# Moving one chunk's normalisation, and the issue of loads, inside the start of a fused attention and feed-forward kernel

## The diff under test

In group 0, the fifth row chunk (index 4) is loaded on an earlier signal (piece 0 of V's weights, not piece 1), and VectorE measures and normalises it ahead of the first three decays of V and the first two state updates, not after them; ScalarE computes its root before the third chunk's K is passed. TensorE turns it before the fourth chunk's V projection, not after. In the steps of the own chunks, GpSimd issues the weight loads (from the second step on) after the wait for the previous chunk's turned K and Q, and ScalarE issues the row loads after K's second half is passed, from the second step on also after that wait.

```diff
--- before.py
+++ after.py
@@ -380,7 +380,7 @@
             if n == 3:
                 e.wait_ge(s("wk_landed2"), 16)
             if n == 4:
-                e.wait_ge(s("wv_landed1"), 16)
+                e.wait_ge(s("wv_landed0"), 16)
             src = xa_h if n < 8 else x_h
             e.dma_start(out=xland[row_buffer(n)][:, :], in_=src.ap()[n % 8 * 128:(n % 8 + 1) * 128, :]
                         ).then_inc(s(f"x_landed{row_buffer(n)}"), 16)
@@ -524,7 +524,8 @@
             for m in range(8):
                 if m >= 2:
                     carry(g, 8 + m - 2)
-                load_next(g, 8 + m)
+                if m == 0:
+                    load_next(g, 8)
                 e.wait_ge(s("state_mm"), 15 * g + 8 + m - 1)
                 if m >= 2:
                     e.wait_ge(s("qk_placed"), 32 * (8 * g + m - 1))
@@ -533,6 +534,8 @@
                     carry(g, 7)
                 if 8 * g + m:
                     e.wait_ge(s("qk_placed"), 32 * (8 * g + m))
+                if m:
+                    load_next(g, 8 + m)
                 rotate(turn_own(g, m, 1), own(g, m, 2), qtok)
         carry(3, 14)
         for mi in range(64):
@@ -656,11 +659,9 @@
                     attend(8 * g - 1)
                 if p:
                     add_to_state(g, p - 1)
-                if g == 0 and p > 3:
+                if g == 0:
                     turn_normed("ln1", p + 1, xn[(p + 1) % 2])
                 project(ahead(g, p, 1), lambda k: xlna[:, of_chunk(k, p)], WV[g], "wv_landed" if p == 0 else None, 16 * (g + 1))
-                if g == 0 and p == 3:
-                    turn_normed("ln1", 4, xn[0])
                 if g and p == 0:
                     score(8 * g - 1)
             for m in range(8):
@@ -848,9 +849,9 @@
         pass_part(ahead(0, 1, 0), ktok[1])
         root("ln1", 3)
         place_normed("ln1", 3, xlna, 3)
+        root("ln1", 4)
         e.wait_ge(s("state_mm"), 1)
         pass_part(ahead(0, 2, 0), ktok[0])
-        root("ln1", 4)
         for g in range(4):
             for p in range(0 if g else 3, 8):
                 if p >= 2:
@@ -868,12 +869,14 @@
                     root("ln1", p + 2)
             for m in range(8):
                 i = 8 * g + m
-                if g == 0 and m < 5:
-                    load_x(11 + m)
                 e.wait_ge(s("state_mm"), 15 * g + 8 + m - 1)
                 if m >= 2:
                     e.wait_ge(s("qk_placed"), 32 * (i - 1))
                 pass_part(own(g, m, 0), ktok[m % 2])
+                if g == 0 and 1 <= m < 5:
+                    e.wait_ge(s("qk_placed"), 32 * m)
+                if g == 0 and m < 5:
+                    load_x(11 + m)
                 if g == 3 and m == 7:
                     load_x_again(0)
                 copy_v(own(g, m, 1), i)
@@ -1029,13 +1032,13 @@
         measure_x(3)
         norm_x(3)
         rotary_products(turn_ahead(0, 2), ahead(0, 2, 0), cosp, sinp, 2)
+        measure_x(4)
+        norm_x(4)
         decay_v_ahead(0, 0)
         decay_v_ahead(0, 1)
         update_state(0, 0)
         decay_v_ahead(0, 2)
         update_state(0, 1)
-        measure_x(4)
-        norm_x(4)
         for g in range(4):
             for p in range(0 if g else 3, 8):
                 if g == 0:
```

## The computation

```python
x = x + attn(layernorm(x))
x = x + ffn(layernorm(x))

# attn: q, k, v = x @ Wq, x @ Wk, x @ Wv (16 heads of 128); q, k rotated; per chunk of 128 rows:
inter = einsum('bhcd,bhde->bhce', qi * q_decay, kv)
scores = einsum('bhcd,bhsd->bhcs', qi, ki) * dmask
intra = einsum('bhcs,bhse->bhce', scores, vi)
kv = r_C * kv + einsum('bhcd,bhce->bhde', ki * k_decay, vi)
out = rms_norm(inter + intra) @ Wo

# ffn
hidden = fwht(silu(x @ W1.T) * (x @ W3.T))
out = hidden @ W2.T
```

## The kernel as it stood

| what | value |
|---|---|
| time, median of 3 | 2133.44 us (2132.74 to 2135.16) |
| profiled execution, its own time | 2136.75 us |
| its span on the slowest core | 2135.2 us (cores: 2123.3 to 2135.2) |
| TensorE busy | 2086.3 us, 98% |
| VectorE, ScalarE, GpSimd busy | 38%, 11%, 13% |
| chain that ended last | PE 93%, DMA 4%, DVE 2% |

### Its profile

One profiled execution on the slowest core, in us unless ns is written; L12 is line 12 of the kernel. 1 busy time (PEld: TensorE's weight loads), 2 busy tenths in 40 slices (PEclk: granted clock), 3 DMA queues, 4 the chain that ended last, 5 costly groups with the idle time before them and its releaser, 6 DMA issues.

```text
span 2135.2 us, 28033 instructions; the slowest of 8 cores (2123.3 to 2135.2 us)
## 1 busy us (share of the span) xinstructions
PE 2086.3 (98%) x10352; PEld 973.9 (46%) x10352; DVE 814.5 (38%) x1305; ACT 243.2 (11%) x370; POOL 269.5 (13%) x476
## 2 busy tenths in 40 slices
PE   5889999999999999999999999999999999999999
PEld 2445444444444444444444444444444434444444
DVE  4655334243355421221412134413322593343432
ACT  2222010010011121111111111111111000000000
POOL 1223323333330000000000000000000000000000
PEclk9999999999999999999999999999999999999999
DMA  9763712615544644444444444444444654566662
GB/s 215 186 131 65 136 30 57 111 34 94 94 83 124 196 129 76 73 74 75 75 73 74 75 74 74 73 76 74 75 73 76 187 179 154 181 172 212 174 211 79
DMA packets 114275, 236.26 MB, mean 111 GB/s; under 512 B 59104, under 2 KB 59232, under 8 KB 110048
## 3 DMA queue, kind: packets, MB, share of 16 engines
q0 software_dynamic: 27648, 100.68, 28.6%
q1 hardware_dynamic: 73824, 93.35, 15.2%
q10 hardware_dynamic: 12672, 40.46, 5.8%
HBM read 305.74 MB, written 16.78 MB: 151 GB/s over the span
## 4 chain that ended last, share of the span: by engine, by line
PE 93%; DMA 4%; DVE 2%; issue 1%; POOL 0%; ACT 0%; DVEq 0%; ACTq 0%; SPq 0%; POOLq 0%
PE pP L557 28%; PE pl L741 20%; PE pg L732 20%; PE p L748 19%; DMA slotB<-wv_t 2%; DMA qkT<-qtok 1%; PE pX L577 1%; PE pg L720 1%; PE pg L719 1%; PE pA L613 1%; DMA w2land<-w_t 0%; PE pS L586 0%; DVE xln L1133 0%; DVE mom L931 0%; PE pg L696 0%
## 5 line engine op out<-in xcount | busy, mean ns | idle before, releaser
L741 PE MATMUL pl<-xln,wb 128*128 128x512 bf16 x2016 | 445.4, 379 | 0.0
L732 PE MATMUL pg<-xln,wb 128*128 128x512 bf16 x2016 | 445.4, 379 | 0.0
L748 PE MATMUL p<-wb,hid 128*128 128x512 bf16 x1856 | 402.5, 379 | 4.2 <-DVE xln L1133 4.2
L1144 DVE TENSOR_TENSOR htmp<-gsil,pl 128x1024 bf16<-128x1024 bf16 x64 | 78.2, 1222 | 652.2 <-PE pl L741 640.2
L741 PEld LDWEIGHTS pl<-xln,wb 128*128 128x128 bf16 x2016 | 197.3, 98 | 237.9
L732 PEld LDWEIGHTS pg<-xln,wb 128*128 128x128 bf16 x2016 | 197.3, 98 | 237.8
L748 PEld LDWEIGHTS p<-wb,hid 128*128 128x128 bf16 x1856 | 181.0, 98 | 225.3 <-issue 8.4
L1132 DVE TENSOR_TENSOR wb<-w2land 128x512 bf16<-128x512 f32 x128 | 88.4, 691 | 182.4 <-PE p L748 166.4
L908 ACT ACTIVATE gsil<-pg 128x1024 bf16<-128x1024 f32 x64 | 65.6, 1025 | 771.0 <-PE pg L732 771.0
L1112 DVE TENSOR_TENSOR hid<-hid 128x1024 bf16<-128x1024 bf16 x160 | 110.3, 690 | 9.7
L1113 DVE TENSOR_TENSOR hid<-hid 128x1024 bf16<-128x1024 bf16 x160 | 109.7, 685 | 0.0
(11 more groups left out here) (104 smaller groups left out, 1672.0 us busy)
## 6 DMA issues: line engine op xcount, KB each, us to landing
wb<-w_t POOLq DMA_DIRECT2D x128, 512.0 KB, 5.1
w2land<-w_t SPq DMA_DIRECT2D x128, 512.0 KB, 4.4
xland<-xa SPq DMA_DIRECT2D x8, 1024.0 KB, 13.3
xs<-x ACTq DMA_DIRECT2D x8, 1024.0 KB, 6.3
xp_s<-xs ACTq DMA_DIRECT2D x8, 1024.0 KB, 4.4
xland<-x ACTq DMA_DIRECT2D x6, 1024.0 KB, 6.4
xlna<-wo_t POOLq DMA_DIRECT2D x8, 512.0 KB, 5.5
xln<-xp_s ACTq DMA_DIRECT2D x16, 256.0 KB, 13.0
```

The lines of the kernel that those rows point to most:

```text
L732: mm = e.matmul(pg[par][:, HALF[half]], wb1[par][:, k * 128:(k + 1) * 128], xln[:, col(k, half)], start=(k == 0), stop=(k == 15))
L741: mm = e.matmul(pl[par][:, HALF[half]], wb3[par][:, k * 128:(k + 1) * 128], xln[:, col(k, half)], start=(k == 0), stop=(k == 15))
L748: return e.matmul(p8[tc][:, :], hid[:, hs:hs + 128], w2_tile(mblk, d, p), start=(at == 0), stop=(at == 63))
L1144: e.tensor_mul(htmp[par][:, :], gsil[par][:, :], pl[par][:, :]).then_inc(s("gated"), 1)
```

## A guess before measuring

The prediction took TensorE to bound the kernel, so only its idle time counts. About 4 us from moving the norm and 8 us from later loads made 12 us less, 2121.5 us, between 2114 and 2129.

## Timing with the edit

About level: a run takes 0.41% less time than it did.

The changed kernel takes 2126.0 us (median of 6), the kernel before 2134.79 us on the same chip (median of 6). The ratio is 0.9959, 95% interval 0.9946 to 0.9973, so the change takes off 8.8 us (0.0041 x 2134.79) and lies clear of noise. All ratios here leave out executions in which a die ran at a lower clock, which the medians of some kernels contain, so for the experiments only ratios are given.

A forecast was written before the change was run, and what follows sets the result against it.

The forecast's parts named there:

- TensorE bounds, only its idle time counts: Whole kernel: TensorE sets the time; in the changed stretch three gaps stand on the chain, 4.80, 4.72 and 3.33 us.
- The two gaps behind turned Q go, some 10 us with slow matmuls, 8 us net: Own chunks' scores: later loads remove gaps of 4.72 and 3.33 us plus about 2 us of slow matmuls; counted 8 us.
- the allowance for cores with smaller gaps: Own chunks: a core with smaller gaps gains less and may become the slowest, so the later loads count 8 us.
- some 5 us: Turns of Q and K: without loads beside them about 3.5 us, some 5 us sooner than the worst, 9.4 us.
- slow matmuls behind the gaps: TensorE: sixteen matmuls took 6.21 instead of 3.61 us after the first gap; about 2 us expected behind the other two.
- The row load of the first own step now starts beside the first turn of K: First own step: this row load may give back some of the later loads' gain; no separate size given.
- Of the 7.4 us in front of the fifth chunk's K about 4 are saved: Fifth chunk's K: moving the norm saves about 4 of 7.4 us; V's decay and state matmuls come 2 to 3 us later.
- The strongest way to the other side: Fifth chunk's rows land late, VectorE holds decays another 5 us or more, own steps wait: 2138 us; chance of slower 0.07.
- the first term: Fifth chunk's norm moved ahead of V's first decay: about 4 us saved of the 7.4 us the gap before its K cost.

## Review

### Why the prediction was right in the main and wrong in one term

**What made the kernel faster.** The cause is the later issue of the row and weight loads in the own steps. With that edit alone the kernel took 0.9956 of the time before, the whole change 0.9959; with the norm moved alone it took 0.9992, which is no difference that can be told. In the kernel before, the DMA turn of the first own chunk's Q was issued in the same microsecond as a 512 KB weight load and 1 us behind a 1 MB row load; it landed after 9.4 us, and the score that needs it, with TensorE behind it, waited 4.72 us. With the loads issued after it, the turn landed in 2.8 us and the score did not wait. The turn itself is issued no sooner, 13.7 us after the start of that chunk's K projection in both kernels (100.53 to 114.25 us before, 99.77 to 113.48 us after); only its landing changed. On average over the cores, the time from the first to the fourth own chunk's K projection fell from 43.6 to 35.8 us, and the core that had been slowest gained most (48.0 against 35.8 us).

**"TensorE bounds, only its idle time counts" held.** On the slowest core TensorE's busy time hardly changed (2086.3 to 2083.8 us). Its idle time fell from 48.9 to 39.8 us, all of it in the first 150 us, where it fell from 36.7 to 27.6 us. So the first 150 us hold three quarters of the idle time before, and not almost all of it.

**"The two gaps behind turned Q go, some 10 us with slow matmuls, 8 us net" held, in part by luck.** On the average core it was 7.8 us, 43.6 less 35.8. But the gaps of 4.72 and 3.33 us are those of the slowest core, and there 12.2 us went (48.0 to 35.8), since the slow matmuls behind them cost more than the 2 us put down for them: 1.91, 4.79, 1.81 and 4.56 us where the same groups take 1.06 and 3.62 us, 3.7 us too much. The second gap stood on only three of the eight cores (2.3 to 3.5 us); the allowance for cores with smaller gaps brought the sum back to 8. The prediction had a turn without loads land "some 5 us" sooner than the worst; its own figures, 9.4 less 3.5 us, give 5.9, and nothing hangs on it. The slow matmuls on the slowest core before:

```profile
124.17 1.91 PE L577 MATMUL pX<-small_s,xn 128*128 128x128 bf16 x16
125.88 4.79 PE L557 MATMUL pP<-slotC,xln 128*128 128x512 bf16 x16
...
141.81 1.81 PE L577 MATMUL pX<-small_s,xn 128*128 128x128 bf16 x16
143.42 4.56 PE L557 MATMUL pP<-slotC,xln 128*128 128x512 bf16 x16
```

The prediction expected slow matmuls behind the gaps without saying why. In the kernel before, the clock granted to TensorE fell in and behind the gap of 4.72 us, here in three stretches of 4 us (busy time of each engine, then the granted clock, the DMA share and GB/s):

```profile
120.00:124.00 4.00, 0.21 (x3) 0.24 (x4) 0.18 (x1) 0.20 (x1) 0.00 (x0) 0.68 0.64 127
124.00:128.00 4.00, 4.00 (x25) 2.62 (x24) 2.97 (x4) 1.94 (x2) 0.00 (x0) 0.50 0.16 33
128.00:132.00 4.00, 4.00 (x28) 2.19 (x27) 1.15 (x3) 0.30 (x1) 0.25 (x1) 0.97 0.00 0
```

After the idle stretch one whole window runs at 0.50, which is 1.2 GHz of 2.4; the projection that took 4.79 us starts in it.

**"The row load of the first own step now starts beside the first turn of K" held, and cost nothing.** On the slowest core that turn landed in 5.3 us after the change against 3.6 us before, and the later turns of K, issued behind the loads, took 7.5 to 9.9 us; but the matching Q comes some 6 us later and the score waits for that one anyway.

**"Of the 7.4 us in front of the fifth chunk's K about 4 are saved" was wrong; about 1 us was.** The wait of 4.80 us and the 2.6 us of slow matmuls behind it did go. The step that failed is the price: the prediction charged only the order of work on VectorE, 2 to 3 us, and took the earlier load of the rows for free. It was not. The rows are on the engines that carry V's weights, and these were full before as after, with a DMA share of 1.01 to 1.05 in all windows of 4 us between 40 and 56 us in both kernels. What each queue moved from 34 to 48 us on the slowest core (packets, MB, share of 16 engines; q0 carries the weights, q1 the rows), first before, then after:

```profile
q0 software_dynamic: 452, 1.65, 72.5%
q1 hardware_dynamic: 192, 1.44, 29.4%
```
```profile
q0 software_dynamic: 367, 1.36, 61.2%
q1 hardware_dynamic: 277, 2.01, 40.0%
```

The rows got 0.57 MB more and the weights 0.29 MB less; on the eight cores, the rows 1.07 to 1.44 MB before and 1.86 to 2.15 MB after, the weights 1.65 to 1.83 MB before and 1.28 to 1.40 MB after. The Trainium skill ("DMA: Bandwidth & Descriptors", section on queues, rings and completion order) says that each DMA engine takes turns between its queues packet by packet. The four lines fit that, with 644 packets in both kernels and 85 of them passed from the weights to the rows, but they do not show the order of the packets. The third piece of V's weights then came late on every core, with TensorE waiting 3.46 to 4.64 us for it instead of at most 1.29 us, and the matmuls behind that wait ran slow too (on the slowest core 1.87 and 1.91 us for four instead of 1.03). The gap had moved from the fifth chunk's K to a place in front of it. On the slowest core K of the fourth chunk started 6.8 us later (58.74 instead of 51.95 us): 3.5 us of that lie in the start of the third piece, 2.2 us in the slow matmuls between it and the turn of the fourth chunk, and only 1.0 us behind that turn, where TensorE now waited 0.88 us for the decay. So the order on VectorE, priced at 2 to 3 us, cost 1.0 us on top, and the earlier load, priced at nothing, 5.8 us. With the fifth chunk's rows put back on the later signal of the kernel before, the wait for the piece fell to 0.8 to 1.3 us, and the rows moved 1.04 to 1.28 MB in the same 14 us, which shows that the earlier load made it; but then VectorE waited 6.5 to 7.6 us for the rows and TensorE 6.5 to 7.6 us for the decay behind them. With the sixth chunk's rows held back until that piece had landed, the wait for the piece stayed at 3.7 to 4.8 us on seven of eight cores, so the fifth chunk's 1 MB alone does it.

**The strongest way to the other side** (rows late, VectorE holding the decays) came true in part: the first decay ran at 56.25 instead of 49.23 us. Of the time that VectorE held it, 2.24 us were a wait for the rows and 5.25 us one for ScalarE's root, which stands behind the placing of the fourth chunk and so behind the late weight piece. It did no net harm because these 7 us stood against the 7.4 us saved in front of the fifth chunk's K, and because the gain from the later loads does not depend on it.

**The sum.** Forecast were 12 us, 4 from the norm and 8 from the loads. Measured were 8.8 us; averaged over the cores the traces show 1.1 us up to the first own K (99.7 to 98.7 us, unrounded 1.06) and 7.8 us from there to the fourth, 8.8 us together. From the fourth own K to the end nothing changed (1986.3 and 1986.4 us on average). The shortfall is the first term. That the average agrees so closely with the measured time is partly chance, for the time is that of the slowest core: in the two profiled executions it fell by 11.6 us (2135.2 to 2123.6 us), and the median of the executions by 8.8 us.

### What to carry to other kernels

A load that is issued early need not be free when the DMA engines are full: here it took 0.29 MB in 14 us from the weights that TensorE was waiting for, so ask whose wait it lengthens before moving it. A small transfer that a busy engine waits for should be issued ahead of large ones with time to spare, and the large ones put where a transfer with slack takes the delay. When two gaps stand one behind the other on an in-order engine, closing the second with the means that open the first moves the idle time and does not remove it; a run of each half by itself shows that at once.

### What the runs showed of the hardware that was not expected

The DMA turn of the first own chunk's Q, 128 x 512 bf16 within the core, landed in 2.5 to 3.1 us over the eight cores with neither load issued beside it, 4.6 to 6.1 us beside a 1 MB row load, 5.6 to 7.2 us beside a 512 KB weight load and 7.6 to 9.8 us beside both. On seven of the eight cores the smaller load, on GpSimd's queue, delayed it more than the larger one on ScalarE's. Why that is was not tried.

The row loads, the weight loads and the turns come from three issuing engines (ScalarE, GpSimd and SyncE), and this did not keep them apart. The Trainium skill says in "DMA: Bandwidth & Descriptors" under "Issuing engines are not separate DMA queues" that transfers started by these engines run on the same 16 DMA engines and interleave there; the turns' landing times agree.
